# Gathered rows turned as contiguous 32x32 squares, one half of them a step ahead, with the gathers half a step apart

**Profile.** How to read it: one execution, slowest core, us unless ns; L and a number is a source line. 1 busy time by engine, 2 the same in 40 slices (tenths; PEclk the granted TensorE clock), 3 DMA queues, 4 the chain that set the end, 5 groups by cost and what they waited for, 6 DMA issues and landing times.

```text
span 882.6 us, 14955 instructions
## 1 busy us (share of the span) xinstructions
PE 816.6 (93%) x3548; PEld 620.1 (70%) x3549; DVE 658.8 (75%) x1280; ACT 398.7 (45%) x755; POOL 500.0 (57%) x449
## 2 busy tenths in 40 slices
PE   4998889887799899998999999999999998999993
PEld 2454445675587788886787777887888876888882
DVE  4365576684498698877888898888787977898762
ACT  3545567342255345344444545353444534363331
POOL 0033335652565666666665665767666665676662
PEclk8999999899899999999999999999999999999998
DMA  5553566526467566736475675565473645442332
GB/s 191 204 162 115 188 207 190 165 84 162 121 192 205 132 187 154 193 59 178 122 216 147 190 203 158 134 169 131 108 192 62 186 108 169 116 98 56 68 55 44
DMA packets 55110, 128.57 MB, mean 146 GB/s; under 512 B 11760, under 2 KB 15856, under 8 KB 55088
## 3 DMA queue, kind: packets, MB, share of 16 engines
q1 hardware_dynamic: 32624, 88.40, 31.1%
q0 software_dynamic: 22464, 39.94, 23.1%
HBM read 97.30 MB, written 31.00 MB: 145 GB/s over the span
## 4 chain that ended last, share of the span: by engine, by line
PE 36%; issue 15%; DMA 9%; DVE 7%; ACT 4%; ACTq 3%; POOL 2%; DVEq 0%; POOLq 0%
PE bank L1253 35%; DMA xg<-t_rows,gather_idx 5%; DMA out_rows<-y_out,add_idx 4%; ACTq L655 2%; POOL xg L491 1%; PE bank L1228 1%; ACT xt_hi L651 1%; DVE xt_f L994 1%; DVE y_sb L1007 1%; DVE w_lo_odd L918 1%; ACTq L287 1%; POOL list_rows L460 1%; ACT w_hi_odd L553 1%; DVE up_b L1027 1%; DVE ht_lo L1000 1%
## 5 line engine op out<-in xcount | busy, mean ns | idle before, releaser
L491 POOL DMA_INDIRECT xg<-t_rows,gather_idx x288 | 299.1, 1039 | 118.2 <-issue 97.2
L502 POOL DMA_INDIRECT out_rows<-y_out,add_idx x74 | 126.6, 1710 | 119.6 <-ACT y_out L671 66.4
L1253 PE MATMUL bank<-w_hi_even,xt_hi 128*128 128x512 f32 x312 | 125.9, 404 | 3.7 <-issue 2.7
L1253 PE MATMUL bank<-w_hi_odd,xt_hi 128*128 128x512 f32 x288 | 118.4, 411 | 11.4 <-DVE xt_lo L984 10.8
L460 POOL DMA_INDIRECT list_rows<-entry,place x64 | 64.5, 1009 | 113.3 <-DVE place L904 95.6
L1253 PE MATMUL bank<-w_hi_even,xt_lo 128*128 128x512 f32 x312 | 122.4, 392 | 0.0
L1253 PE MATMUL bank<-w_lo_even,xt_hi 128*128 128x512 f32 x312 | 121.7, 390 | 0.0
L1253 PE MATMUL bank<-w_hi_odd,xt_lo 128*128 128x512 f32 x288 | 114.5, 398 | 0.0
L1253 PE MATMUL bank<-w_lo_odd,xt_hi 128*128 128x512 f32 x288 | 113.9, 395 | 0.0
L994 DVE STREAM_TRANSPOSE xt_f<-xg 128x256 f32<-128x256 f32 x142 | 89.2, 628 | 21.6 <-DMA xg<-t_rows,gather_idx 21.6
L1018 DVE TENSOR_TENSOR up_a<-bank,bias 128x512 f32<-128x512 f32 x75 | 51.5, 686 | 47.4 <-PE bank L1253 36.3
(11 more groups left out here) (168 smaller groups left out, 1654.1 us busy)
## 6 DMA issues: line engine op xcount, KB each, us to landing
raw<-in_w SPq DMA_DIRECT2D x96, 512.0 KB
bias<-in_b SPq DMA_DIRECT2D x16, 768.0 KB
xg<-t_rows,gather_idx POOLq DMA_INDIRECT x288
k_sb<-in_ctx SPq DMA_DIRECT2D x8, 512.0 KB, 3.8
v_sb<-in_ctx_t SPq DMA_DIRECT2D x8, 512.0 KB, 3.9
t_rows<-t_sb SPq DMA_DIRECT2D x8, 512.0 KB
out_rows<-base SPq DMA_DIRECT2D x8, 512.0 KB
x_sb<-in_x SPq DMA_DIRECT2D x7, 512.0 KB
```

The costliest lines, as they stand in the source:

```text
L491: pool.indirect_dma_start(out=xg[:, k * P:(k + 1) * P].bitcast(F32), out_offset=None, in_=t_bands, in_offset=bass.IndirectOffsetOnAxis(ap= ...
L502: pool.indirect_dma_start(out=out, out_offset=bass.IndirectOffsetOnAxis(ap=add_idx[:].bitcast(U32), axis=0), in_=y_out[:], in_offset=None, ...
L1253: ins = pe.matmul(dst[:], lhs[:, k, :], rhs[:, c], start=n == 0, stop=n == 3 * KT - 1)
```

**Old kernel.**

| | before |
|---|---|
| time, median of 3 runs | 882.3 us (878.38 to 885.73) |
| profiled execution, its own time | 884.69 us |
| its span | 882.6 us |
| granted TensorE clock, mean of the span | 0.974 |
| TensorE busy | 816.6 us (93%), 3548 matmuls |
| VectorE busy | 658.8 us (75%) |
| ScalarE busy | 398.7 us (45%) |
| GpSimd busy | 500.0 us (57%) |
| HBM read, written | 97.30 MB, 31.00 MB |

**Computes.**

```python
t = xf * rsqrt(mean(xf * xf) + EPS) * norm_w          # 2048 x 512
vals, idx = top_k(t @ gate_w.T + gate_b, 4)           # 4 of 16 experts per token
G[token, idx] = softmax(vals)
h = einsum('mh,eoh->emo', t, w1) + b1                 # 512 -> 1024 per expert
a = minimum(h[..., ::2], 7.0)
b = clip(h[..., 1::2], -7.0, 7.0)
act = a * sigmoid(1.702 * a) * (b + 1.0)
y = einsum('emi,edi->emd', act, w2) + b2              # 512 -> 512
out = x + tanh(g) * einsum('me,emd->md', G, y)
```

**Patch.** The weights' rows and the order in which rows are read are changed so that each 32x32 square of a gathered row block is contiguous; `xg` and its two early companions hold plain floats. For the five early blocks, which TensorE turns, ScalarE first copies the rows in the new order into `xe` (`straight_rows`), and the early gathers wait for that copy instead of the turn. The left half of a block's rows is turned at the end of the step before the one in which the right half is turned; the gathers of the right half of block g + 2 and the left half of block g + 3 are issued in step g, and the gather lists are made to match. VectorE splits the low part of two weight pieces in one instruction of 2048 columns instead of two of 1024.

```diff
 # GpSimd
+            def gather(g, half):
+                if isinstance(g, int) and g == 5:
+                    pool.wait_ge(straight_ready, 4)
+                    pool.wait_ge(gathered, 2 * DMA)
+                else:
+                    pool.wait_ge(turned[half], g - 5)
+                pool.wait_ge(rows_listed[half], g - 4)
...
             def block(e, parity, g, before, first, share):
-                gather(g + 2)
+                gather(g + 2, 1)
+                gather(g + 3, 0)
                 add_rows(g)
-            gather(5)
+            gather(5, 0)
+            gather(5, 1)
             add_rows(2)
+            gather(6, 0)
             add_rows(3)
 # ScalarE
+            def straight_rows(g):
...
+                wait_past(act, xt_mm, g)
+                act.activation(xe[:].rearrange("p (k b f) -> p k b f", k=KT, b=BANDS),
+                               rows_of(g)[:].rearrange("p (b k f) -> p k b f", k=KT, b=BANDS), ACT.Copy
+                               ).then_inc(straight_ready, 1)
...
             def block(e, parity, g, before, first, share):
-                c = column(g + 3)
-                list_rows_of(g + 2, c, 0)
+                list_rows_of(g + 2, column(g + 3), 1)
                 hidden_turned(before)
-                list_rows_of(g + 2, c, 1)
                 split_some(e, parity, share, 0, SHARE // 2)
                 gate_of_rows(g)
                 rows_turned(g + 1)
+                list_rows_of(g + 3, column(g + 4), 0)
                 split_some(e, parity, share, SHARE // 2, SHARE)
                 scale_rows(g, listed_of(g))
...
+            straight_rows(3)
             rows_turned(3)
             gate_of_rows(3)
+            straight_rows(4)
             act.wait_ge(bands_in, BANDS * DMA)
 # VectorE
-            def split_lo(e, parity, k):
+            def split_lo(e, parity, k, pieces=1):
-                c = slice(k * PIECE, (k + 1) * PIECE)
-                dve.wait_ge(hi_ready, NPW * e + k + 1)
+                c = slice(k * PIECE, (k + pieces) * PIECE)
+                dve.wait_ge(hi_ready, NPW * e + k + pieces)
...
                 dve.transpose(xt_f[:].rearrange("p k (s t) -> p s k t", s=BANDS)[:, two],
-                              xg[:].bitcast(F32).rearrange("p (s t k) -> p s k t", s=BANDS, k=KT)[:, two]
+                              xg[:].rearrange("p (s k t) -> p s k t", s=BANDS, k=KT)[:, two]
                               ).then_inc(turned[half], 1)
...
                 gate_rows(g, parity)
-                turn_half(g + 1, 0)
                 hidden_lo(before)
                 turn_half(g + 1, 1)
...
                 out_rows(before, 1 - parity if first else parity)
-                split_some(e, parity, share, 0, SHARE)
+                turn_half(g + 2, 0)
+                split_some(e, parity, share)
 # TensorE
             def turn_rows(g):
...
+                pe.wait_ge(straight_ready, g + 1)
                 wait_past(pe, xt_ready, g)
-                rows = rows_of(g)[:].rearrange("p (f k) -> p k f", k=KT)
-                turn(ps_x[:].bitcast(F32R), lambda k: rows[:, k]).then_inc(xt_mm, 1)
+                turn(ps_x[:].bitcast(F32R), xe_r).then_inc(xt_mm, 1)
 # host
-    w1 = w1.reshape(E, I2 // 2, 2, 128, H // 128).transpose(0, 3, 4, 2, 1).reshape(E, 128, -1)
+    w1 = w1.reshape(E, I2 // 2, 2, 4, H // 128, 32).transpose(0, 3, 5, 4, 2, 1).reshape(E, 128, -1)
```

More of the change, by code:

```diff
@@ L63, in gated_attention_moe @@
     MAXB = T * TOPK // P + E + 6
-    MAXG = MAXB + 8
+    MAXG = MAXB + 9
     PAIRS = J * TOPK
@@ L110, in gated_attention_moe @@
         bias = sb("bias", [P, 2, 3 * H])
-        xg = sb("xg", [P, H], F32R)
+        xg = sb("xg", [P, H])
         early_rows = ExitStack()
-        xg_second = sb("xg_second", [P, H], F32R, early_rows)
-        xg_third = sb("xg_third", [P, H], F32R, early_rows)
+        xg_second = sb("xg_second", [P, H], F32, early_rows)
+        xg_third = sb("xg_third", [P, H], F32, early_rows)
         early_rows.close()
@@ L188, in gated_attention_moe @@
         band_i = sb("band_i", [P, 1], I32, a)
+        raw_words = ExitStack()
+        xe_r = sb("xe_r", [P, H], F32R, raw_words)
+        raw_words.close()
+        xe = sb("xe", [P, H], F32, a)
         a.close()
@@ L242, in gated_attention_moe @@
         rows_listed = sem("rows_listed_left"), sem("rows_listed_right")
-        act_gate = sem("act_gate")
+        act_gate, straight_ready = sem("act_gate"), sem("straight_ready")
         turned = sem("turned_left"), sem("turned_right")
@@ L476, in gather_early @@
                 pool.indirect_dma_start(
-                    out=into[:].bitcast(F32), out_offset=None, in_=t_rows,
+                    out=into[:], out_offset=None, in_=t_rows,
                     in_offset=bass.IndirectOffsetOnAxis(ap=first_idx[:, k:k + 1], axis=0)).then_inc(landed, DMA)
[L480 to L494, removed]
+            def gather(g, half):
[5 more added lines that the diff above has]
+                pool.wait_ge(rows_listed[half], g - 4)
+                pool.sem_inc(pool_gate, 1)
+                for k in (2 * half, 2 * half + 1):
+                    pool.indirect_dma_start(
+                        out=xg[:, k * P:(k + 1) * P], out_offset=None, in_=t_bands,
+                        in_offset=bass.IndirectOffsetOnAxis(ap=gather_idx[:, k:k + 1].bitcast(U32), axis=0)
+                    ).then_inc(rows_in[half], DMA)
             def add_rows(n):
@@ L521, in _ @@
             pool.wait_ge(t_out, DMA * B)
-            pool.wait_ge(xt_mm, 2)
+            pool.wait_ge(straight_ready, 2)
             gather_early(3, lists[:, 2:3, 0], xg, gathered)
@@ L540, in _ @@
             pool.wait_ge(added, DMA * (last + 1))
-            for half in range(2):
-                pool.wait_ge(rows_in[half], 2 * DMA * (last - 2))
+            pool.wait_ge(rows_in[0], 2 * DMA * (last - 1))
+            pool.wait_ge(rows_in[1], 2 * DMA * (last - 2))
             pool.wait_ge(gathered, 2 * DMA)
@@ L606, in gate_sigmoid @@
                 act.activation(sig[:], diff[:], ACT.Sigmoid).then_inc(sig_ready, 1)
+            def straight_rows(g):
+                if g in (1, 4):
+                    act.wait_ge(second_in, DMA * (1 if g == 1 else 2))
+                elif g == 2:
+                    act.wait_ge(third_in, DMA)
+                else:
+                    act.wait_ge(gathered, DMA * {0: 1, 3: 2}[g])
+                wait_past(act, xt_mm, g)
+                act.activation(xe[:].rearrange("p (k b f) -> p k b f", k=KT, b=BANDS),
+                               rows_of(g)[:].rearrange("p (b k f) -> p k b f", k=KT, b=BANDS), ACT.Copy
+                               ).then_inc(straight_ready, 1)
             roots(0)
@@ L627, in round_ @@
                 turned_out(b - 1)
+                if isinstance(b, int) and b == B - 1:
+                    straight_rows(0)
                 if q_row:
@@ L708, in _ @@
             gate_of_rows(0)
+            straight_rows(1)
             rows_turned(1)
+            straight_rows(2)
             gate_sigmoid(B - 1)
@@ L737, in _ @@
             rows_turned(4)
+            list_rows_of(6, column(7), 0)
             scale_rows(3, lists[:, BPE, :])
@@ L912, in enter @@
                 ins.then_inc(carry_ready, 1)
-            def split_lo(e, parity, k):
-                c = slice(k * PIECE, (k + 1) * PIECE)
-                dve.wait_ge(hi_ready, NPW * e + k + 1)
+            def split_lo(e, parity, k, pieces=1):
+                c = slice(k * PIECE, (k + pieces) * PIECE)
+                dve.wait_ge(hi_ready, NPW * e + k + pieces)
                 dve.tensor_tensor(w_lo[parity][:, c], raw[:, c], w_hi[parity][:, c].bitcast(F32), ALU.subtract
-                                  ).then_inc(lo_ready, 1)
+                                  ).then_inc(lo_ready, pieces)
             def lists_and_counters():
@@ L1007, in out_rows, with split_some @@
                 dve.tensor_tensor(y_sb[:], ps_y[:], bias[:, parity, 2 * I:], ALU.add).then_inc(y_ready, 1)
-            def split_some(e, parity, share, start, end):
+            def split_some(e, parity, share):
                 if share < 3 and not (isinstance(e, int) and e == E - 1):
-                    for k in range(share * SHARE + start, share * SHARE + end):
-                        split_lo(e + 1, 1 - parity, k)
+                    split_lo(e + 1, 1 - parity, share * SHARE, SHARE)
             def gate_rows(g, parity):
@@ L1135, in _ @@
             dve.wait_ge(xt_mm, 5)
+            turn_half(5, 0)
             start_b = own.base + own.k
@@ L1227, in turn @@
                 for k in range(KT):
-                    ins = pe.transpose(dst[:, k * P:(k + 1) * P], src(k), ident_r[:])
+                    ins = pe.transpose(dst[:, k * P:(k + 1) * P], src[:, k * P:(k + 1) * P], ident_r[:])
                 return ins
             def turn_rows(g):
[L1232 to L1237, removed]
+                pe.wait_ge(straight_ready, g + 1)
                 wait_past(pe, xt_ready, g)
```

(5 more changed lines are left out.)

**Effect.** The edit cost 1.4% of the run time.

The changed kernel takes 896.4 us (median of 10 runs, 891.08 to 906.42) against 884.16 us of the kernel before beside it (10 runs): ratio 1.0137, 95% interval 1.0097 to 1.0176. It is slower by 1.4%, where 873 us was forecast. One of the ten runs (906.42 us) fell in a slower state of the chip and is left out of the ratio. The profiled execution took 897.04 us, its span is 895.3 us, its mean granted clock 0.973 (before 0.974).

The account below looks back on a forecast made before the run. The prediction took TensorE to bound the expert steps. From 882.3 us it took 9 for waits and 3 for the clock and added 2.5 for early copies: about 873 us, 863 to 886 us in 8 cases of 10.

Parts of the forecast that it names:

- TensorE bounds the steps, and the lead of the left half takes away its waits for `xt_lo`: Expert steps: TensorE is the bound; turning the left half a step ahead removes most waits for xt_lo, about 9 us.
- The clock gives 3 us back: TensorE in the steps: waits lowered the granted clock for some products; an estimated 3 us come back over the steps.
- The early copies add 2 to 3 us: Five early blocks: a ScalarE copy between gather and turn, on the path for blocks 1, 3 and 4, adds 2 to 3 us.
- The faster turn and the merged split shorten VectorE's step, but no wait of TensorE is bought by that alone.: VectorE in the steps: its step gets shorter, but this alone removes no TensorE wait; no term in the sum.
- The other side: GpSimd's add behind two gathers overruns the step, delaying hidden rows 0.2 us a step: 896 us; slower by over 1%: 0.20.

**Why the prediction was wrong.**

The main cause of the outcome is the merged split of the weights. With it the changed kernel takes 896.4 us; with the two splits of 1024 columns put back, and all else of the change kept, it takes 871.3 us, which is 1.0% faster than the kernel before (ratio 0.9896, 0.9851 to 0.994). Put alone into the kernel before, the merge costs 1.2% (891.9 against 881.7 us).

How it costs: a GpSimd gather that starts inside a split is held until 0.8 us after the end of that VectorE instruction. Inside a split of 2048 columns such a gather took 2.17 us on average, inside one of 1024 columns 1.08 us. In the new order this hits one gather in each of the 42 steps that split, against 12 gathers in all in the kernel before, since the turn of the left half releases GpSimd right before the split begins. ScalarE stands in its own order behind the landing of those rows, its next high piece of the weights comes late, the merged split can't begin without it, and the low part of the hidden rows (`ht_lo`) comes late to TensorE: 21.3 us of waits from 240 us on, with two splits 6.5.

Two runs part the length of the merged split from its later start. With the merge put alone into the kernel before, the split never waited for ScalarE, so the 1.2% is the length; each of its 11 held gathers was followed 8 to 10 us later by a wait of TensorE for `xt_lo`, and from 300 us on such waits came to 18.6 us, where they were 10.5 before. In the new order, with two splits that wait for both high pieces, the kernel took 878.9 us; so of the 2.4% between two splits and the merge some 0.8% are the later start and 1.6% the length (ratios 0.9896, 0.9973 and 1.0137 to the kernel before), each to about half a per cent; the single profiles give about half each.

Point by point:

- **TensorE bounds the steps, and the lead of the left half takes away its waits for `xt_lo`: about 9 us.** Right in its mechanism. From 236 us on the waits for `xt_lo` were 10.5 us before and none after, and with two splits the kernel gains: 881.7 to 871.3 us. That it is the lead and not the faster turn was shown too: with the contiguous squares and the copies alone the kernel took 881.5 us beside 880.8 us. The size is less sure: with two splits TensorE's waits for `ht_lo` and those with no releaser named are 10.6 us together, where they were 4.0, and over the 70 steps from the fifth block's hidden rows to the last's TensorE was idle 8.8 us where it had been 14.9, so 6 us less and not 9. Why the rows landed late was not asked: all 7 waits for `xt_lo` of the kernel before came 7 to 10 us after a gather that a split had held.
- **The clock gives 3 us back, as each of those waits lowered it.** Not each did: in the steps before, the granted clock fell three times to 1.2 GHz, for 3.4 us each, at the three longest waits for `xt_lo` (2.5, 2.9 and 3.6 us), and at none of the four short ones. At half the speed, that is 5.1 us lost. In the changed kernel it fell twice in the steps, after waits for `ht_lo` of 2.5 and 2.2 us; the mean of the whole is 0.973 (before 0.974), so nothing came back. In the profile with two splits it did not fall in the steps at all. Over all runs of that comparison the mean is 0.978 with two splits and 0.975 before (4 and 7 runs), about 2 us, and single runs overlap.
- **The early copies add 2 to 3 us.** Not borne out as a loss of the whole. TensorE waited 4.7 us in 2 waits for a copy, where it had waited 5.4 us for two early gathers to land, and the squares with the copies alone moved the time by 0.15%, inside its interval. The start-up of single traces differs by more than the sum at issue: a wait for `ht_lo` there ended at 231.77 us before, 235.53 in the changed kernel and 227.81 with two splits. So the term is neither confirmed nor refuted.
- **"The faster turn and the merged split shorten VectorE's step, but no wait of TensorE is bought by that alone."** This is the step that failed. VectorE's own time did fall, 2276 ns for 2448, but the merge was put at nothing for TensorE, and it cost some 21 us (ratio 1.0137 with it, 0.9896 without). The trace of the kernel before held the sign of its price: gathers that start inside a split took 1.43 us, the others 1.02 us. Its dependence on ScalarE's second piece stood in the diff.
- **The other side, 896 us through the add behind two gathers.** The number came out by luck, as the cause did not. The kernel with two splits keeps the add there, 2.2 us after the end of `y_out` (before 0.94), and is faster than the kernel before. ScalarE's waits for the add's landing were 113.2 us before and 105.3 after (from 236 us on). With the add put ahead of the left half's gathers the kernel took 980.5 us; with that and two splits 939.4 us. The place of the add was one that the new order needs.

**What to carry to other kernels.**

Merging two instructions of VectorE is not free when GpSimd issues DMAs beside them: look in the trace at the duration of a DMA instruction that starts inside the VectorE instruction and of one away from it, and at what a longer one holds up. A merged instruction also waits for the last of its inputs; where another engine delivers them piece by piece that is a later start. When several changes come together and the time is close to a number that one of them could explain, undo each alone before one is believed.

**What the runs showed of the hardware.**

An indirect DMA instruction of GpSimd that starts inside a VectorE subtraction with two SBUF inputs ends later by a fixed time after that instruction. For gathers this was 0.81 to 0.83 us: 12 of the kernel before, 42 of the changed one, 42 with two splits and 11 with the merge alone, with instructions of 1.2 and 2.3 us. Adds are held likewise: 17 of the kernel before took 2.0 us, ending 1.5 us after the split, the others 1.62. Shorter VectorE instructions do the same: 29 gathers of the kernel before that start inside the subtraction for `xt_lo` (two SBUF inputs) took 0.95 to 1.39 us. The clipping of `up_b`, with one SBUF input, holds too (26 gathers, 0.95 to 1.13 us). Inside instructions that read PSUM, and inside the turns, gathers took 0.94 to 0.98 us. Order counts: 14 gathers that start within 0.01 us of a split's start took 0.94 to 0.95 us, and those splits 1.26 us, where the other 70 took 1.22.

In the Trainium skill, page "SBUF — State Buffer", section "Who interferes with whom", it is said that a VectorE instruction with two SBUF inputs contends with a GpSimd instruction that reads SBUF, and that the shared pair of ports is an exclusive lock. By that rule the gather would wait for the whole split however long it is, and the trace agrees: 2.17 us for gathers that start inside 2048 columns, 1.08 us inside 1024. The same section infers that `tensor_tensor` leaves the making of DMA descriptors alone; here the indirect DMAs were held, and the measurement decides.

The kernel's time reacts to the order on one engine far more than to busy time: moving the add ahead of two gathers, with no other edit, cost a tenth (ratio 1.0137 to 1.1114; 896.4 and 980.5 us).
